# The first two sequence blocks turned by TensorE and run side by side over each chunk's weights

**Profile.** How to read it: one execution, slowest core, us unless ns; L and a number is a source line. 1 busy time by engine, 2 the same in 40 slices (tenths; PEclk the granted TensorE clock), 3 DMA queues, 4 the chain that set the end, 5 groups by cost and what they waited for, 6 DMA issues and landing times.

```text
span 569.5 us, 7465 instructions; the slowest of 8 cores (556.4 to 569.5 us)
## 1 busy us (share of the span) xinstructions
PE 504.6 (89%) x2298; PEld 231.7 (41%) x2344; DVE 259.8 (46%) x366; ACT 186.6 (33%) x287; POOL 165.6 (29%) x245
## 2 busy tenths in 40 slices
PE   0410799959999999999999999999999999999997
PEld 0200444424444444444444444444444444444443
DVE  4000344334654554745454767675763571561012
ACT  2200212116142245232343244335361651741311
POOL 3800013111322312221321322125333633633531
PEclk9955699979999999999999999999999999999999
DMA  7999999966461129240132488984125304301012
GB/s 183 129 150 176 177 205 178 32 82 210 154 172 10 28 39 294 95 130 19 20 79 106 148 226 144 150 148 147 20 55 186 110 38 148 112 37 75 38 52 97
DMA packets 48375, 65.51 MB, mean 115 GB/s; under 512 B 35664, under 2 KB 35664, under 8 KB 47824
## 3 DMA queue, kind: packets, MB, share of 16 engines
q1 hardware_dynamic: 44592, 46.16, 32.2%
q0 software_dynamic: 3744, 18.88, 20.7%
HBM read 60.83 MB, written 14.68 MB: 133 GB/s over the span
## 4 chain that ended last, share of the span: by engine, by line
PE 79%; DMA 15%; ACT 2%; issue 2%; DVE 1%; POOL 1%; SPq 0%; DVEq 0%; ACTq 0%; POOLq 0%
PE pp L188 40%; PE pp L233 19%; DMA xhatT<-xn 14%; PE pp L216 10%; PE pp L202 10%; DMA xin<-x 1%; ACT xn L367 1%; ACT xhatT L373 1%; DVE bst L262 1%; POOL rstd L462 0%; DVE ss L276 0%; POOL nmr L464 0%; DVE rs L317 0%; DVE kk L271 0%; DVE yy L283 0%
## 5 line engine op out<-in xcount | busy, mean ns | idle before, releaser
L188 PE MATMUL pp<-xhatT,wA 128*128 128x512 bf16 (+1 forms) x1295 | 285.1, 380 | 59.8 <-DVE xhatT L329 43.0
L188 PEld LDWEIGHTS pp<-xhatT,wA 128*128 128x128 bf16 x1320 | 131.5, 100 | 212.4 <-issue 64.8
L491 POOL TENSOR_TENSOR y<-yy,sg 128x512 bf16<-128x512 f32 x32 | 42.6, 1330 | 99.5 <-DVE yy L286 99.5
L233 PE MATMUL pp<-wF_v,ksq 128*128 128x512 bf16 x252 | 57.5, 379 | 0.2
L233 PE MATMUL pp<-wF_r,xr 128*128 128x512 bf16 x250 | 57.4, 379 | 0.3
L216 PE MATMUL pp<-xk,wF_k 128*128 128x512 bf16 x251 | 55.6, 379 | 0.3
L202 PE MATMUL pp<-wo,y 128*128 128x512 bf16 x250 | 55.6, 379 | 0.3
L317 DVE TENSOR_TENSOR rs<-pp,rs 128x512 f32<-128x512 f32 x32 | 21.9, 690 | 73.1 <-PE pp L233 73.1
L271 DVE TENSOR_TENSOR kk<-pp,kk 128x512 f32<-128x512 f32 x32 | 22.0, 689 | 72.7 <-ACT kk L380 57.1
L489 POOL COPY carry<-ss 128x1 f32<-128x1 f32 x24 | 4.4, 183 | 143.4 <-DVE ss L276 143.4
L515 POOL TENSOR_TENSOR xf<-xf,rs 128x512 f32<-128x512 f32 x24 | 31.1, 1299 | 51.2 <-DVE rs L317 51.1
(11 more groups left out here) (32 smaller groups left out, 306.4 us busy)
## 6 DMA issues: line engine op xcount, KB each, us to landing
xin<-x SPq DMA_DIRECT2D x16, 512.0 KB, 10.5
x<-x SPq DMA_DIRECT2D x16, 512.0 KB, 8.1
out<-x SPq DMA_DIRECT2D x15, 512.0 KB, 2.9
xf<-out SPq DMA_DIRECT2D x12, 512.0 KB, 5.1
out<-xf SPq DMA_DIRECT2D x12, 512.0 KB, 3.0
wA<-w_attn POOLq DMA_DIRECT2D x6, 768.0 KB, 57.2
wA<-w_attn POOLq DMA_DIRECT2D x6, 512.0 KB, 51.6
wA<-w_attn POOLq DMA_DIRECT2D x10, 256.0 KB, 19.4
```

The costliest lines, as they stand in the source:

```text
L188: ins = pe.matmul(bank(name, b, c)[:, lo:hi], wA[:, c, m, kc * 128:(kc + 1) * 128], xhatT[:, b % 2, kc, lo:hi], start=(kc == 0), stop=(kc ...
L233: ins = pe.matmul(bank(name, b, i)[:, :], src[:, kc, t * 128:(t + 1) * 128], w[:, kc * D + h * 512: kc * D + (h + 1) * 512], start=(kc == ...
L491: po.tensor_tensor(y2[:, y2_slot(b, c), :], yy[:, u % 2, :], sg[:, u % 2, :], OP.mult).then_inc(y2_done, 1)
```

**Old kernel.**

| | before |
|---|---|
| median time | 575.54 us |
| the profiled execution's own time | 571.28 us |
| its span, slowest core (core 0) | 569.5 us |
| spans of the eight cores | 556.4 to 569.5 us |
| mean granted TensorE clock of core 0 | 0.961 |
| TensorE busy | 504.6 us (89%) |
| VectorE busy | 259.8 us (46%) |
| ScalarE busy | 186.6 us (33%) |
| GpSimd busy | 165.6 us (29%) |
| `w_attn` and `w_out` to SBUF | 12.58 MB written, on one queue |

**Computes.**

```python
def layer(x):                                   # x: [8, 2048, 1024] float32
    h = layernorm(x)
    h = rsqrt(sum(h*h, -1) + EPS) * h * gamma * 1024**0.5
    q, k, v, g = h @ wq, h @ wk, h @ wv, h @ wg
    a = sigmoid(h @ wa)
    y = q * scan(a, k * v)                      # s[t] = a[t] * s[t-1] + (k*v)[t]
    x = x + (y * silu(g)) @ wo
    h = layernorm(x)
    prev = shift_by_one_row(h)
    r = sigmoid((mu_r*h + (1-mu_r)*prev) @ W_r.T)
    f = square(relu((mu_k*h + (1-mu_k)*prev) @ W_k.T))
    return x + r * (f @ W_v.T)
```

**Modification.** Blocks 0 and 1 are turned on TensorE: eight `transpose`s of a tile go to one PSUM bank, and VectorE copies the bank to `xhatT` and multiplies by gamma in that copy. Blocks 2 and 3 keep the DMA transpose and the gamma on ScalarE. The units of the first two blocks are ordered anew: chunks 0 to 4 of block 0, chunks 0 to 4 of block 1, then chunks 5, 6 and 7 of both in turns, then the out projections of both blocks. The weights of chunks 2 to 4 come in five parts each instead of two. `yy` is dropped, its two products are written over `kk`, so the next copy of k into `kk` waits for `y2_done`. `y2` has a slot for each chunk of two blocks. The loads of x for block 1 wait for the last part of chunk 1 (two of them), 2 and 3.

```diff
-PARTS = {c: ((0, 1), (1, 2), (2, 3), (3, 4), (4, 5)) if c < 2 else ((0, 2), (2, 5)) for c in range(NCH)}
+PARTS = {c: ((0, 1), (1, 2), (2, 3), (3, 4), (4, 5)) if c < 5 else ((0, 2), (2, 5)) for c in range(NCH)}
+PAIR = ([(0, c) for c in range(5)] + [(1, c) for c in range(5)]
+        + [(b, c) for c in range(5, NCH) for b in range(2)])
+TURN_AT = {(0, 3): (0, 1), (0, 4): (2, 3)}
+NORM_1 = {(0, 1): (0, 1), (0, 2): (2,), (0, 3): (3,)}
+APPLY_1 = {(0, 2): (0, 1), (0, 3): (2, 3)}
+NORM_2 = {(1, 2): (0,), (1, 3): (1,), (1, 4): (2,), (0, 5): (3,)}
+APPLY_2 = {(1, 3): (0,), (1, 4): (1,), (1, 7): (2, 3)}
+UNITS = PAIR + [(b, c) for b in range(2, NB) for c in range(NCH)]
...
-    yy = sb("yy", [128, 2, L], F32)
-    y2 = sb("y2", [128, NCH + 1, L], BF16)
+    y2 = sb("y2", [128, 2 * NCH, L], BF16)
+    ident = sb("ident", [128, 128], BF16)
...
# TensorE
+        def turn(b, t):
+            take("t", b, t)
+            pe.wait_ge(applied[1], NT * b + t + 1)
+            for kc in range(NCH):
+                ins = pe.transpose(
+                    bank("t", b, t)[:, :].bitcast(BF16)[:, kc * 128:(kc + 1) * 128],
+                    xn[:, t % 2, kc * 128:(kc + 1) * 128], ident[:, :])
+            ins.then_inc(full_of("t", b, t), 1)
...
# in project
+                if name == "a":
+                    for t in TURN_AT.get((b, c), ()):
+                        turn(1, t)
+                if (b, c, lo) == (0, 0, 0) and name in ("a", "q"):
+                    turn(0, 2 if name == "a" else 3)
...
+        pe.wait_ge(ident_in, 16)
+        turn(0, 0)
+        turn(0, 1)
         project(0, 0, 0, 256)
         project(0, 0, 256, 512)
-        for b in range(NB):
-            for c in range(NCH):
-                if (b, c) != (0, 0):
-                    project(b, c)
-                if c == 0 and b > 0:
-                    out_projection(b - 1)
+        for b, c in UNITS:
+            if (b, c) != (0, 0):
+                project(b, c)
+            if (b, c) == PAIR[-1]:
+                out_projection(0)
+                out_projection(1)
+            if (b, c) == (3, 0):
+                out_projection(2)
...
# VectorE
+        def turned_tile(b, t):
+            if (b, t) == (0, 0):
+                ve.wait_ge(gam_in, 16)
+            wait_full(ve, "t", b, t)
+            ve.tensor_tensor(
+                xhatT[:, b, :, t * 128:(t + 1) * 128],
+                bank("t", b, t)[:, :].bitcast(BF16).rearrange("p (k n) -> p k n", n=128),
+                gam[:, :].unsqueeze(2).to_broadcast([128, NCH, 128]), OP.mult
+            ).then_inc(free_of("t", b, t), 1)
...
-            ve.tensor_tensor(yy[:, s, :], ss[:, s, :], bank("q", b, c)[:, :], OP.mult).then_inc(free_of("q", b, c), 1)
+            ve.tensor_tensor(kk[:, s, :], ss[:, s, :], bank("q", b, c)[:, :], OP.mult).then_inc(free_of("q", b, c), 1)
...
-            ve.tensor_tensor(yy[:, s, :], yy[:, s, :], bank("g", b, c)[:, :], OP.mult).then_inc(free_of("g", b, c), 1)
+            ve.tensor_tensor(kk[:, s, :], kk[:, s, :], bank("g", b, c)[:, :], OP.mult).then_inc(free_of("g", b, c), 1)
...
# ScalarE
         def key(b, c):
...
             wait_full(ac, "k", b, c)
             if u >= 2:
-                ac.wait_ge(scanned, u - 1)
+                ac.wait_ge(y2_done, u - 1)
...
+            if (b, c) == PAIR[-1]:
+                for t in range(NT):
+                    apply(2, 0, t, x1, x2n)
+                times_gamma(2)
+                for t in range(NT):
+                    apply(2, 1, t, x1, x2n)
...
# GpSimd
         po.wait_ge(ready_p, 1)
+        po.dma_start(ident[:, :], id_d[:, :]).then_inc(ident_in, 16)
+        po.wait_ge(xin_in[0], 16)
+        load_weights(0, 0)
         for t in range(NT):
             root(1, 0, t)
-            load_weights(0, t)
-        load_weights(0, 4)
+            load_weights(0, t + 1)
...
# SyncE
+        for t, c in enumerate((1, 1, 2, 3)):
+            sp.wait_ge(w_in[c, 4], 16)
+            sp.wait_ge(applied[1], t + 1)
+            load_x(1, t)
+        for t in range(NT):
+            sp.wait_ge(applied[1], NT + t + 1)
+            load_x(2, t)
+        for t in range(NT):
+            reload(0, t)
+        for t in range(NT):
+            turn(1, 2, t)
+        for t in range(NT):
+            sp.wait_ge(applied[1], 2 * NT + t + 1)
+            load_x(3, t)
+        for b in range(2):
+            for t in range(NT):
+                spill(b, t)
+                turn(2, b, t)
+                if t > 0:
+                    reload(b + 1, t - 1)
+            reload(b + 1, NT - 1)
```

More of the change, by code:

```diff
@@ L19 @@
 PAD = 16
-PARTS = {c: ((0, 1), (1, 2), (2, 3), (3, 4), (4, 5)) if c < 2 else ((0, 2), (2, 5)) for c in range(NCH)}
[L24 to L29, removed]
+PARTS = {c: ((0, 1), (1, 2), (2, 3), (3, 4), (4, 5)) if c < 5 else ((0, 2), (2, 5)) for c in range(NCH)}
[7 more added lines that the diff above has]
+UNITS = PAIR + [(b, c) for b in range(2, NB) for c in range(NCH)]
+POS = {u: n for n, u in enumerate(UNITS)}
+GROUPS = [("t", 0, _t) for _t in range(NT)]
+for _b, _c in UNITS:
+    for _m in MATS:
+        GROUPS.append((_m, _b, _c))
+        if _m == "a" and (_b, _c) in TURN_AT:
+            GROUPS += [("t", 1, _t) for _t in TURN_AT[_b, _c]]
+    if (_b, _c) == PAIR[-1]:
+        GROUPS += [("o", 0, i) for i in range(8)] + [("o", 1, i) for i in range(8)]
+    if (_b, _c) == (3, 0):
+        GROUPS += [("o", 2, i) for i in range(8)]
 for _b in range(NB):
@@ L48, in build_program @@
     gam_d = nc.dram_tensor("gamma", [128, NCH], F32, kind="ExternalInput")
+    id_d = nc.dram_tensor("ident", [128, 128], F32, kind="ExternalInput")
     mu_d = nc.dram_tensor("mu", [128, 2 * NCH], F32, kind="ExternalInput")
@@ L117, in build_program @@
     wf_in = [sem("wf_in%d" % i) for i in range(3)]
-    small_in = sem("small_in")
+    gam_in = sem("gam_in")
+    mu_in = sem("mu_in")
+    ident_in = sem("ident_in")
     xin_in = [sem("xin_in%d" % t) for t in range(NT)]
@@ L129, in build_program @@
     applied = {w: sem("applied%d" % w) for w in (1, 2)}
-    gam_v = sem("gam_v")
     gam_s = sem("gam_s")
@@ L159, in y2_slot @@
     def y2_slot(b, c):
-        return NCH if c == 0 and b % 2 else c
+        return NCH * (b % 2) + c
     def mixed(b, j):
@@ L178, in project @@
                     pe.wait_ge(w_in[c, m], 16)
+                if c == 0 and m == 0 and b < 2:
+                    for t in range(lo // 128, hi // 128):
+                        wait_free(pe, "t", b, t)
                 for kc in range(NCH):
[L180 to L187, removed]
+                    if c == 0 and m == 0 and b >= 2:
+                        pe.wait_ge(gam_s, NCH * (b - 2) + kc + 1)
                     ins = pe.matmul(
@@ L196, in out_projection @@
                 pe.wait_ge(wo_in, 16)
-            pe.wait_ge(y2_done, NCH * (b + 1))
+            pe.wait_ge(y2_done, POS[b, NCH - 1] + 1)
             for i in range(8):
@@ L264, in statistics @@
             ve.bn_aggr(mv[w][:, t, :], bst[w][:, t, :]).then_inc(agg[w], 1)
+        def turned_tile(b, t):
[7 more added lines that the diff above has]
+            ).then_inc(free_of("t", b, t), 1)
         def unit(b, c):
-            u = NCH * b + c
+            u = POS[b, c]
             s = u % 2
@@ L275, in unit @@
                 ve.wait_ge(carried, min(u - 1, NCH * (NB - 1)))
+            if b > 0:
+                ve.wait_ge(carried, POS[b - 1, c] + 1)
             ve.tensor_tensor_scan(
@@ L278, in unit @@
                 OP.mult, OP.add).then_inc(scanned, 1)
+            for t in TURN_AT.get((b, c), ()):
+                turned_tile(1, t)
             wait_full(ve, "q", b, c)
             ve.wait_ge(scanned, u + 1)
-            if u >= 2:
-                ve.wait_ge(y2_done, u - 1)
-            ve.tensor_tensor(yy[:, s, :], ss[:, s, :], bank("q", b, c)[:, :], OP.mult).then_inc(free_of("q", b, c), 1)
+            ve.tensor_tensor(kk[:, s, :], ss[:, s, :], bank("q", b, c)[:, :], OP.mult).then_inc(free_of("q", b, c), 1)
             ve.wait_ge(sg_done, u + 1)
             wait_free(ve, "q", b, c)
-            ve.tensor_tensor(yy[:, s, :], yy[:, s, :], bank("g", b, c)[:, :], OP.mult).then_inc(free_of("g", b, c), 1)
+            ve.tensor_tensor(kk[:, s, :], kk[:, s, :], bank("g", b, c)[:, :], OP.mult).then_inc(free_of("g", b, c), 1)
         def residual(b):
@@ L319, in vector_program @@
         ve.memset(xh2T[:, :, PAD - 1:PAD], 0.0).then_inc(ready_v, 1)
-        for t in range(NT):
+        for t in range(3):
             statistics(1, 0, t, xin)
-        ve.wait_ge(small_in, 32)
-        ve.tensor_scalar(om[:, :], mu[:, :], -1.0, 1.0, OP.mult, OP.add).then_inc(ready_v, 1)
[L324 to L341, removed]
+        turned_tile(0, 0)
+        turned_tile(0, 1)
+        statistics(1, 0, 3, xin)
+        turned_tile(0, 2)
+        turned_tile(0, 3)
+        ve.wait_ge(mu_in, 16)
+        ve.tensor_scalar(om[:, :], mu[:, :], -1.0, 1.0, OP.mult, OP.add).then_inc(ready_v, 1)
+        j = 0
+        for b, c in UNITS:
```

(126 more changed lines are left out.)

**Effect.** New time over old: 0.9399, so faster.

The changed kernel takes 535.42 us (median of 11 runs, 534.79 to 540.80) against 573.92 us for the kernel before (median of 10, 565.73 to 576.05). The ratio is 0.9399, with a 95% interval of 0.9350 to 0.9447: 6% faster. All ratios leave out executions over 1.5% above the kernel's fastest, so this one is nearer to 1 than the quotient of the two medians, 0.933, and the medians of the experiments leave out those in which cores of a die ran at a lower clock.

What follows compares the result with a forecast made beforehand. TensorE was taken to bound the kernel, busy 504.6 of 569.5 us. The terms -39.1 - 2 - 1.5 + 6 + 9 summed to -27.6 us, so 548 us, range 538 to 564.

Steps and rivals of the forecast that it cites:

- the waits of 24.2, 8.8 and 6.1 us go: TensorE's waits for block 0's second turned half, for weights, and near 120 us for block 1's turned tiles vanish: -39.1 us.
- first projection earlier: At the kernel's head, TensorE's start comes at about 17 us instead of 18.8: -2 us.
- turns on TensorE: 64 transposes of blocks 0 and 1 added on TensorE, by estimate 0.1 us each: +6 us.
- new waits on weights: By 56 us, at chunk 4, 10.6 MB must have landed, 188 GB/s on average; 5 us of TensorE weight waits.
- waits behind the pair of blocks: After blocks 0 and 1, ScalarE's gamma for block 2 and key(2, 0) stand behind earlier norms: 4 us.
- less work at the low clock: The second low-clock stretch, 0.72 in the 10 us from 60 us, some 2.6 us of work, shrinks: -1.5 us.
- The strongest way to no gain: Early loads stay at 130 GB/s, 10.6 MB land at 82 us, TensorE waits 26 us instead of 5: 574 us.

**Why the prediction was right in its direction and too small in its size.**

The main cause of the gain is that the transposes of blocks 0 and 1 left the DMA engines, where each of them had to take turns with the weight loads. The kernel before had a transpose that took 40.5 us; with the weights held back until block 0 was turned, it took 9.5 us and the kernel 558.25 us; with all turns of both blocks on TensorE and the rest of the change but the old order of units the kernel took 540.03 us (ratio 0.9438, 0.9375 to 0.9501), 31.9 us less than before, of 38.5 in all. The new order adds 4.6 us to that by the medians, within the intervals of the two ratios. Without the turns, with everything else of the change, the kernel took 584.14 us, 12 us more than the kernel before in that session. Both blocks had to go: with block 0 alone on TensorE the kernel took 551.18 us, with a wait of 19.2 us behind block 1's transposes where it had been 6.1.

The prediction was 548 us, with 538 as its lower end; 535.42 us were measured. Step by step, each against the traces of the slowest cores, whose spans differ by 35.3 us (569.5 to 534.2), where the prediction had 27.6:

| step of the prediction | predicted | measured |
|---|---|---|
| the waits of 24.2, 8.8 and 6.1 us go | -39.1 | -39.1 |
| first projection earlier | -2 | -2.0 (18.82 to 16.79 us) |
| turns on TensorE | +6 | +3.9 behind the start |
| new waits on weights | +5 | +2.5 |
| wait for the last tile of x of block 1 | 0 | +5.1 |
| waits behind the pair of blocks | +4 | 0 |
| less work at the low clock | -1.5 | -1.9, an estimate |
| block 0's first 32 matmuls | 0 | -1.9 (7.04 to 5.13 us) |
| not located | | -1.9, what is left over |

- The removed waits were right, and so was what lies behind the 24.2 and the 6.1 us: a DMA transpose among weight loads. But the 6.1 us were said to fall when TensorE wanted block 1's turned tiles. It stood earlier, inside chunk 6 of block 0, because ScalarE waited 17.4 us for a transpose to release its `xn` buffer and left a PSUM bank full meanwhile. With block 0 alone turned on TensorE, the same wait of ScalarE was 30.1 us and TensorE's 19.2 us. ScalarE's wait in the kernel before, us in total, times, longest:

```profile
ACT xn L367 <- DMA xhatT<-xn: 21.3, 3, 17.4
```

- The turns were priced at 0.1 us each, and cost 0.09 (5.8 us for 64). But the first 16 of them, 1.9 us, lie ahead of the first projection, whose start was in the sum already: they were counted twice.
- The weights came sooner than was feared. The worry was the 130 GB/s that the kernel before moved from 20 to 30 us among its transposes; from 40 to 110 us the changed kernel moved 188 to 234 GB/s in each 10 us. The strongest way to no gain, 574 us at 130 GB/s, needed a rate that did fall to 117 from 20 to 30 us, but not for long.
- One step failed outright: the wait behind the first two blocks, where their out projections now stand together. ScalarE's gamma for block 2 and the norm of block 1 were taken to hold TensorE for 4 us; the two out projections together, 27.8 us, cover both, and TensorE has no wait after 70.5 us.
- The low clock was about right in its sum and not in its place. In the kernel before TensorE worked 11.6 us at a granted clock of 0.50, that is at 1.2 GHz: 1.9 us from 34.6 us, 4.8 from 60.7 and 4.9 from 122.1. In the changed kernel it was 7.8 us: 3.4 from 26.3 us and 4.4 from 69.7, behind the waits of 2.5 and 5.1 us. Half of the difference, 1.9 us, is the estimate in the table. The prediction looked at the window from 60 us only. The long idle stretches here are paid for twice, in waiting and in work at 1.2 of 2.4 GHz behind it.
- Block 0's first 32 half-width matmuls took 7.04 us before and 5.13 us after (4.09 + 1.04), which no term had. 24 of the 32 before and 13 after have records of 0.37 to 0.42 us, as those under a granted clock of 0.50 have, and the rest 0.27 us; but the profile gives both stretches a granted clock of 1.00, so the cause is not shown.
- One wait was overlooked: the last tile of x of block 1 is asked for only when the last part of chunk 3 is there, at 55.6 us, lands at 64.7, and TensorE waits 5.1 us for it at 64.6 us.

The steps account for 7.7 us of the 12.6 between 548 and 535.4. The remaining 5 us lie in the base. The sum started from 575.5 us, two executions; ten gave 573.9. And the profile that the 35.3 us are counted from was of an execution of 571.28 us, 2.6 us under that median. The kernel before varies by 10 us from run to run. That this comes from its transposes is not shown across runs, but within one execution the wait for block 0's second half was 24.2 to 45.1 us on the eight cores. The range should have had room for that on the lower side.

It is not shown what the smaller weight loads of chunks 2 to 4 are worth in the changed kernel, where no transpose runs beside them; in the kernel before they alone brought 564.48 us against 571.96 in the same session.

**What to carry to other kernels.**

A small-packet DMA on the path, above all a transpose, should not run beside a long stream of large-packet loads: count the packets of both queues in the window of the wait, and if they are equal, the transfer goes at the pace of the other's packets. Then move it to an engine with time to spare, hold the stream until it is through, or cut the stream's loads smaller. For block 0 alone they gave 551, 558 and 564 us here, from 572. A change of order that halves the need for weights is worth little until the wait ahead of it is gone, and can bring the next one on: with the DMA transposes kept, the order and the rest of the change cost 12 us. When the wait for one block is removed, look at once at when the next block's transfer is issued: here TensorE waited 19.2 instead of 6.1 us behind block 1's transposes when only block 0 was mended. And ask which buffer a slow transfer keeps: the wait reached TensorE through ScalarE and a full PSUM bank, about one and a half chunks before the transposed data were wanted.

**What the runs showed of the hardware.**

- The two queues moved equal numbers of packets in windows that lie well inside a transpose: 984 and 987 in the kernel before, 911 and 910 with the weights held back, 705 and 705 with block 0 alone on TensorE, from 64 to 84 us:

```profile
q0 software_dynamic: 705, 3.36, 98.8%
q1 hardware_dynamic: 705, 0.18, 6.9%
```

- A DMA transpose of one 128 x 1024 bf16 tile landed in 3.0 us when the weights had all landed, and in up to 49.9 us beside them. The Trainium skill, in "Advanced Engine Details and Errata", section "X-Bar Transpose (TRN2)", says that transpose DMAs are as fast as regular ones. Beside a stream of 4.8 KB packets (3.36 MB / 705) that does not hold here: in the fence above, 0.18 MB went through the transposes' queue while 3.36 MB of regular loads went through the other. The measurement decides.
- The transposes took a small part of the engines' time: their queue had 16.4% from 26 to 44 us in the kernel before, where that of the weights had 97.1%, and 6.9% in the fence above. The weights alone in the same windows were not measured, so what the sharing cost them is not shown.
- Two tiny loads set the head of the changed kernel: the 32 KB identity landed 10.2 us after its issue and the 4 KB gamma 11.2 us after, both beside the loads of x, and TensorE's first turn and VectorE's first copy from a bank waited for them.
